# Two layers of a decoder: gate products issued one tile earlier, a normalisation and a transpose moved within an attention slot

### Which function is being tuned?

```python
x = layernorm(x + latent_attention(x))        # 16 heads, causal, low-rank projections, rotary part
x = layernorm(x + cross_attention(x, ctx))    # 16 heads of 16
x = layernorm(x + quantized_ffn(x))           # below
# act_quant(x): s = 127 / max|row|; round(x * s) / s;  weights rounded to -1, 0, 1 times their mean
h = silu(act_quant(x) @ w_gate.T) * (act_quant(x) @ w_up.T)     # 256 -> 1024
y = act_quant(h) @ w_down.T                                     # 1024 -> 256
```

### What does the change do?

Three places change the order of issue; no instruction is added or removed.

- Feed-forward: TensorE issues the gate products of tile n+3 behind the up products of tile n+2 and ahead of the down products of tile n; before, those of tile n+2 stood ahead of the turn of tile n. ScalarE copies the turned hidden rows of tile n ahead of the Silu of tile n+3.
- First attention: ScalarE normalises sequence s-2 between groups 2 and 3 of slot s; before, behind group 3. The second attention keeps its place.
- Both attentions: TensorE turns the first half of the maxima of sequence s+1 behind step B of group 2; before, behind step A. ScalarE copies and spreads them later to match.

```diff
-                for step in ("A", "turn", "B", "C"):
+                for step in ("A", "turn", "B", "C") if g == 0 else ("A", "B", "turn", "C"):
...
                     scores(s, 2, "A")
-                    if live(s + 1):
-                        turn_maxima(s + 1, 0)
                     if live(s - 1):
                         turn_out(s - 1, 1)
                     scores(s, 2, "B")
+                    if live(s + 1):
+                        turn_maxima(s + 1, 0)
...
                         exponentials(s, 2, "A")
-                    if live(s + 1):
-                        copy_maxima(s + 1, 0)
                     if live(s):
                         round_piece(piece_of(s, 1))
                         exponentials(s, 2, "B")
                     if live(s + 1):
-                        spread_maxima(s + 1, 0)
+                        copy_maxima(s + 1, 0)
                     if live(s):
                         evacuate(s, 0)
+                    if live(s + 1):
+                        spread_maxima(s + 1, 0)
...
                         exponentials(s, 2, "C")
-
+                    if first and live(s - 2):
+                        normalize(s - 2)
+                    if live(s):
                         exponentials(s, 3, "A")
...
                         exponentials(s, 3, "C")
-                    if live(s - 2):
+                    if not first and live(s - 2):
                         normalize(s - 2)
...
-                            if more:
-                                if t == 0:
-                                    pe.wait_ge(xT_ready, 2 * j + e + 2)
-                                gate_products(n + 2, 1 - e, t)
                             turn_hidden(n, t)
                             if more:
                                 up_products(n + 2, 1 - e, t)
+                                if n + 3 < TILES:
+                                    if t == 1:
+                                        pe.wait_ge(xT_ready, 2 * j + e + 3)
+                                    gate_products(n + 3, 1 - e if t == 0 else e, 1 - t)
                             pe.wait_ge(row_added, n + 1)
                             down_products(n, t)
...
                 up_products(1, 0, 1)
+                pe.wait_ge(xT_ready, 2)
+                gate_products(2, 1, 0)
...
                 gate_tile(1, 0, 1, 0)
+                gate_tile(2, 1, 0, 1)
                 for n in range(TILES):
                     i, t = divmod(n, TT)
-                    if n + 2 < TILES:
-                        gate_tile(n + 2, 1 - i % 2, t, i + 1)
                     integers_of_hidden(n, t)
+                    if n + 3 < TILES:
+                        gate_tile(n + 3, (n + 3) // TT % 2, 1 - t, (n + 3) // TT)
```

### Where does the old version spend its time?

How to read it: one execution, slowest core, us unless ns; L and a number is a source line. 1 busy time by engine, 2 the same in 40 slices (tenths; PEclk the granted TensorE clock), 3 DMA queues, 4 the chain that set the end, 5 groups by cost and what they waited for, 6 DMA issues and landing times. The chain is left out here.

```text
span 1974.2 us, 33206 instructions
## 1 busy us (share of the span) xinstructions
PE 1755.3 (89%) x12378; PEld 1454.8 (74%) x12378; DVE 1160.6 (59%) x2316; ACT 923.9 (47%) x1742; POOL 472.4 (24%) x777
## 2 busy tenths in 40 slices
PE   3699999975999999878868969979999999999997
PEld 2577777754887787645558969968888888888886
DVE  4566677743677777567756869944345353452533
ACT  2367777651556555545546746644133231331311
POOL 3433444011112212045526845500000000000000
PEclk9799999988999999989968989989999999999999
DMA  4955665607876777061000023240001010010000
GB/s 154 203 130 131 130 137 130 130 5 206 188 166 169 170 151 167 14 221 44 1 1 1 1 94 118 97 153 11 12 22 33 1 33 11 22 33 1 22 15 19
DMA packets 107315, 165.09 MB, mean 84 GB/s; under 512 B 13808, under 2 KB 85872, under 8 KB 102768
## 3 DMA queue, kind: packets, MB, share of 16 engines
q1 hardware_dynamic: 102032, 158.73, 32.0%
q10 hardware_dynamic: 5120, 4.20, 1.2%
HBM read 116.23 MB, written 54.00 MB: 86 GB/s over the span
## 5 line engine op out<-in xcount | busy, mean ns | idle before, releaser
L2208 ACT ACTIVATE ffn_hidden_slots<-ps,ffn_sh 128x512 f32<-128x512 f32 x128 | 88.1, 688 | 424.2 <-PE ps L2094 424.2
L2094 PE MATMUL ps<-ffn_uT_hi,h 128*128 128x512 f32 x512 | 200.2, 391 | 2.3 <-DVE ffn_uT_lo L2251 2.3
L2094 PE MATMUL ps<-ffn_gT_hi,ffn_h 128*128 128x512 f32 x512 | 199.7, 390 | 2.0 <-DVE ffn_gT_lo L2264 2.0
L2094 PE MATMUL ps<-ffn_gT_lo,ffn_h 128*128 128x512 f32 x512 | 199.8, 390 | 0.0
L2094 PE MATMUL ps<-ffn_uT_lo,h 128*128 128x512 f32 x512 | 199.6, 390 | 0.0
L649 ACT ACTIVATE cross_probs<-ps 128x512 f32<-128x512 f32 x192 | 115.2, 601 | 103.7 <-PE ps L459 65.8
L649 ACT ACTIVATE latent_probs<-ps 128x512 f32<-128x512 f32 x192 | 115.4, 602 | 97.2 <-PE ps L459 55.4
L148 POOL TENSOR_TENSOR shifted<-moments,eps 128x4 f32<-128x4 f32 x8 | 1.6, 199 | 659.3 <-DVE moments L2284 659.3
L886 DVE TENSOR_REDUCE latent_neg_max<-ps 128x2 f32<-128x512 f32 (+1 forms) x192 | 129.7, 681 | 42.5 <-PE ps L438 31.7
L2262 DVE CAST ffn_hT_hi<-ffn_hidden_slots 128x512 fp32r<-128x512 f32 x64 | 27.3, 427 | 195.3 <-ACT ffn_hidden_slots L2208 195.3
L886 DVE TENSOR_REDUCE cross_neg_max<-ps 128x2 f32<-128x512 f32 (+1 forms) x192 | 129.2, 681 | 11.7 <-PE ps L438 11.3
(11 more groups left out here) (430 smaller groups left out, 5280.0 us busy)
## 6 DMA issues: line engine op xcount, KB each, us to landing
latent_split<-latent_qk_hi SPq DMA_DIRECT2D x16, 512.0 KB, 3.1
latent_split<-latent_qk_lo SPq DMA_DIRECT2D x16, 512.0 KB, 4.1
queries<-latent_split SPq DMA_DIRECT2D x32, 256.0 KB, 5.1
keys<-latent_split SPq DMA_DIRECT2D x32, 256.0 KB, 6.5
cross_split<-cross_qk_hi SPq DMA_DIRECT2D x16, 512.0 KB, 3.4
cross_split<-cross_qk_lo SPq DMA_DIRECT2D x16, 512.0 KB, 4.6
queries<-cross_split SPq DMA_DIRECT2D x32, 256.0 KB, 4.6
keys<-cross_split SPq DMA_DIRECT2D x32, 256.0 KB, 6.1
```

Source lines behind the costliest of these rows:

```text
L2094: last = nc.tensor.matmul(out_ap, a, b, start=start and n == 0, stop=stop and n == 1, **kw)
L2208: nc.scalar.activation(hidden_slots[:, n % 2], ps[:, HIDDEN_BANK + o % 4, :], ACT.Gelu, scale=scales[:, o:o + 1]).then_inc(activated, 1)
```

### What were the times without the change?

| what | value |
|---|---|
| time, median of 3 runs | 1979.62 us (1973.25 to 1983.08) |
| time of the profiled execution, its span | 1975.99 us, 1974.2 us |
| busy share of the span: TensorE, VectorE, ScalarE, GpSimd | 89%, 59%, 47%, 24% |
| stretch 250 to 400 us (first attention), 150 us | TensorE busy 140.32, VectorE 104.68, ScalarE 101.35, GpSimd 44.38 |
| stretch 650 to 840 us (second attention), 190 us | TensorE busy 179.82, VectorE 132.27, ScalarE 109.89, GpSimd 35.22 |
| stretch 855 to 1012 us (quantized feed-forward), 157 us | TensorE busy 126.62, VectorE 119.19, ScalarE 86.50, GpSimd 83.42 |
| granted TensorE clock in these three stretches | 1.00, 0.99, 0.98 of full speed |

### What did the forecast say?

No engine was taken as full in the feed-forward, where waits and a loop bind; TensorE as nearly full in both attentions. 9 (feed-forward) + 5 (maxima) + 1 (normalisation) = 15 us, so 1965 us, range 1953 to 1977.

### Did it help?

Change in run time: -1.1%.

The changed kernel takes 1957.0 us (median of 4 runs, 1956.58 to 1957.92) against 1980.68 us (median of 4, 1973.25 to 1983.08) for the kernel before beside it. The ratio is 0.9887 with a 95% interval of 0.986 to 0.9914, which is about 22 us off (17 to 28 us; the two medians differ by 23.7 us).

What follows compares the result with a forecast made beforehand.

Steps and rivals of the forecast that it cites:

- The normalisation: First attention, ScalarE: normalising in mid-slot takes two activations from before the latent Gelu to before exponentials; 1 us gained.
- The exchange: First attention, TensorE: latent Gelu waits (8.6 us in all) relieved, activations put before exponentials, already waited for 8.1 us.
- The feed-forward: Quantized feed-forward: earlier gate products shorten two VectorE waits, together 0.6 us per state, times 15: 9 us.
- The prediction's steps: Feed-forward: turn starts once GpSimd has rounded, 0.3 us sooner; another 0.3 us off VectorE's wait for the down products.
- The loop that was named as what remains: Feed-forward, untouched: row added, moments, GpSimd statistics, state rounding, hidden rounding, turn, up products; no size given.
- The maxima: Both attentions: turning split maxima one step later removes nearly all TensorE waits (6.6 us in the second); 5 us counted.
- the reason given for counting only part of it: Attentions: VectorE and ScalarE take over some of TensorE's waits for the split maxima, so only 5 us counted.
- The way to a slower kernel: First attention: group 3's exponentials on the path, 1.08 us lost in 16 slots, 17 us; 1993 us; slower 0.07.

### Why was the prediction right, and which terms of it were mis-sized?

The main cause of the measured 22 us is that the first attention's normalisation left a stretch of ScalarE that had no gap and that TensorE waited for: each of the nine slots with a normalisation and a latent Gelu (the first of three Gelus at a slot's end) became 0.97 us shorter by it. With the normalisation moved alone the kernel took 1970.27 us beside 1977.96 us; the first attention became 8.4 us shorter, and the ratio of 0.995 makes it about 10 us. The earlier gate products gave about 8 us in the feed-forward. The later turn of the scores' row maxima gave 3.8 us by the time (1.6 to 6.1), of which only 0.8 us is found in the two attentions.

- **The total.** 15 us were forecast, 1965 us in a range of 1953 to 1977; 1957.0 us was measured. Direction and range held, and the sum was 7 us short. In the profiled executions the three stages gained 17.7 us. Against these stretches the normalisation was forecast 7.4 us too low, the maxima 4.2 us and the gate products 1.2 us too high, so that the sum came as near as it did is in part luck.
- **The normalisation (forecast 1 us, measured 8.4 us in its stretch, about 10 us by the time: the term most mis-sized).** It was priced as an exchange: the Gelu waits that it frees (8.6 us in all) against waits for exponentials that it would add (8.1 us there already). With the normalisation alone in mid-slot the ratio was 0.995 (0.9937 to 0.9964), and a slot of the first attention took 22.16 us in place of 23.13. The exchange had no second side: ScalarE stood idle for 1.01 us ahead of the first exponential of group 3, the last of the four groups of a slot, and the 1.09 us of the normalisation fill that gap, so the exponential came 1.61 us after the one ahead of it (1.60 before), and TensorE's wait for exponentials went from 8.1 to 7.0 us. At the end of the slot the same 1.08 us stood in a chain without a gap: last exponential, normalisation, table load (1.28 us), three Gelus, table load (1.28 us), first exponential. The Gelu wait that went, 0.95 us in each of nine slots, is nearly the whole gain of the stretch. What a place costs was to be read from the idle time ahead of the instruction at that place, not from the total of the waits for that kind of instruction.
- **Why the chain binds.** With the normalisation put behind the Gelus the ratio was 0.9993 (0.998 to 1.0007): TensorE's wait for the latent Gelu vanished and its wait for the exponentials grew from 8.1 to 16.6 us. The chain from last to first exponential was 5.91 us there as before, and 4.94 us with the change; its 0.97 us are the shorter slot's 0.97 us. So what counts is mainly its length; the other order gave 0.21 us a slot (22.92 in place of 23.13). The two table loads are part of it. The Trainium skill, "ScalarE: Activation LUTs", section "What ACT_TABLE_LOAD costs", gives about 1283 ns for a load and about 1380 ns of drain on top, 2.66 us a switch. The trace agrees on the load (1.28 us) and shows no drain on either side of it (the normalisation ends and the load starts at 243.01 us, the load ends at 244.29 us, the Gelu starts at 244.31).
- **The feed-forward (forecast 9 us, measured 7.8 us).** The prediction's steps held: the turn of the hidden rows starts when GpSimd has rounded, and VectorE's wait for the down products before it adds a row fell by 0.37 us where 0.3 was forecast. A state takes 9.07 in place of 9.64 us, 0.57 us less where 0.6 was forecast; the whole stretch gained 7.8 us, which is about 14 such states and not 15. With the gate products alone the stretch was 138.4 us, as in the whole change. The loop that was named as what remains, from the row through GpSimd's statistics to the turn, is in the trace: TensorE waits 0.44 us for GpSimd's rounding at each second tile. One reading was wrong and did no harm: VectorE was called the nearest to full in this stage, but TensorE was (126.62 us busy of 157, against 119.19).
- **The maxima (forecast 5 us, measured 3.8 us by the time, 1.6 to 6.1 us, but 0.8 us in the stages it acts in).** Most of the 5 us was counted on the second attention, where TensorE waited 6.6 us for the split maxima. That wait went, to 1.9 us, as forecast; the reason given for counting only part of it, that other engines take over some waits, was sized too small: with the maxima alone the second attention took 339.3 us in place of 337.2. The first attention, where less was expected, gained: 22.77 us a slot in place of 23.13, 2.9 us in all. That the time came near the forecast is luck. In the second attention the issue of the spreading DMA (0.59 us on ScalarE) moved ahead of a copy that VectorE waits for. With that issue put behind the copy the second attention took 335.5 us; one slot at its end, with no more queries to project, stayed 1.4 us longer than before, since TensorE waits there 1.27 us for a bank that the exponentials still read. The changed kernel doesn't have this better place of the issue; its gain is shown for the stretch, and by one run only.
- **The way to a slower kernel** that was named, 1.08 us lost in every slot of the first attention to late exponentials, didn't happen: the gap of 1.01 us took it.
- **What stays open.** The time for the three parts alone adds up to 25 us (0.995, 0.9981 and 0.9943), the change gave 22 us; the intervals cover the difference. The stretches add up to 17 us for the parts and 17.7 us for the change, so some 4 us of the time is found in no stage that was changed. In the first attention the same code with the maxima moved took 334.9 us in one trace and 337.0 us in another, so the sizes of single stretches carry some 2 us; the periods (22.77 us in both) don't.

### What carries over to other kernels?

Before an instruction is moved on an engine that works in order, read the idle time directly ahead of it at both places: in a stretch without gaps that another engine waits for (here around two table loads) nearly its whole duration was on the path, and in a gap of about its own size it was free. A DMA issued from a computing engine's queue is an instruction of that queue too, here 0.59 us; put it behind what another engine waits for. To size a change in a software pipeline, compare the period of steady slots, which in the first attention repeated within 0.03 us here, rather than total times.

### What was not expected of the hardware?

- Stages that no kernel here touches varied by more than single parts of the change gave: from the last hidden product to the end of the span, the profiled runs took 974.2 us before, 974.0 us after, 977.8 us with the normalisation alone, 971.7 us with the maxima alone, 971.3 us with the gate products alone and 970.6 us with the normalisation behind the Gelus. A difference of a few microseconds between two single traces says nothing until it is traced to a stage.
- ScalarE's copy of the projected queries started only 0.10 us after the DMA issue ahead of it in the program was over (601.64 + 0.59 = 602.23; the copy at 602.33), with 0.46 us of idle time that the profile puts down to issue.
